# One power per pair of norms, the router ahead of gain and shift, and routing in two groups, in a vision tower block

### What does this kernel compute?

```python
h = layernorm(tokens @ W) * gamma                        # x: 8 images, 256 patches each, 256 features
h = concat([cls_tok, h], axis=1)                         # 257 rows per image, 2056 in all
h = h + attention(layernorm(h), w_qkv, w_out, b_out)     # 16 heads of 16, rotary
def ffn(x):                                              # called with layernorm(h)
    xn = (x - mean(x)) * rsqrt(var(x) + 1e-5) * gamma + beta
    probs = softmax(einsum('btd,ed->bte', xn, router_w) / 1.5)   # 8 experts
    w, idx = top_k(probs, 2)
    y_e = silu(xn @ W1[e]) @ W2[e]                       # 256 -> 1024 -> 256
    return sum over the two experts of w * y_e, + x
out = h + ffn(layernorm(h))
```

### What was edited?

The patch norm and the post norm raise one product to the power -1/2 for the second norm's scale in place of two powers one after the other; the post norm signals the scale before it makes what the residual needs. The rows are transposed and multiplied by the router as soon as they are normalised: the gain is folded into the router's weights `r_t`, and `r_shift`, the product of `beta` and the router, is added to the logits; gain and shift of the rows themselves follow on GpSimd. Routing is done in two groups of tiles: the ten of batches 0 to 4 at steps k = 73 to 80, the other seven behind the last step. The lists hold row numbers in two values instead of three, in a multiplication of their own; the three parts of the routing weights are multiplied on VectorE, not GpSimd, and gathered in a second multiplication. Five more 1 MB weight loads leave at steps 52 to 68. Steps of the class row stand one or two later.

```diff
+GROUPS = ((0, 10), (10, 17))
...
-                step.done(pool.tensor_tensor(out=v2, in0=r1, in1=r1, op=ALU.mult))
                 pool.wait_ge(g_stats, j + 1)
-                step.done(pool.tensor_tensor(out=v2, in0=mv[:, 1, par, :, 1], in1=v2, op=ALU.mult))
-                step.done(power(v2, v2))
-                step.done(pool.tensor_tensor(out=s2, in0=v2, in1=r1, op=ALU.mult))
+                step.done(pool.tensor_tensor(out=v2, in0=mv[:, 1, par, :, 1], in1=v2, op=ALU.add))
+                step.done(pool.tensor_tensor(out=s2, in0=v2, in1=mhalf[:, :], op=ALU.pow))
...
-            def post_norm_(stats, t, p, n, ready):
+            def post_norm_(stats, t, p, n, ready, base):
 
                 mu, var = stats
-                r, v2, sx, nx, br, nb, nm = (t[0:p, m, 0:n] for m in range(7))
+                r, sx, nx, br, nb, nm = (t[0:p, m, 0:n] for m in (0, 2, 3, 4, 5, 6))
+                step.done(pool.tensor_scalar(sx, var, 1.0 + EPS, EPS * EPS, ALU.mult, ALU.add))
+                step.done(pool.tensor_tensor(out=sx, in0=sx, in1=mhalf[0:p, 0:n], op=ALU.pow))
+                step.done(pool.tensor_scalar(nm, mu, -1.0, None, ALU.mult))
+                pool.tensor_tensor(out=nx, in0=nm, in1=sx, op=ALU.mult).then_inc(ready, 1)
                 step.done(power(r, var))
-                step.done(pool.tensor_tensor(out=v2, in0=var, in1=r, op=ALU.mult))
-                step.done(pool.tensor_tensor(out=v2, in0=v2, in1=r, op=ALU.mult))
-                step.done(power(v2, v2))
-                step.done(pool.tensor_scalar(nm, mu, -1.0, None, ALU.mult))
-                step.done(pool.tensor_tensor(out=sx, in0=v2, in1=r, op=ALU.mult))
-                step.done(pool.tensor_tensor(out=nx, in0=nm, in1=sx, op=ALU.mult))
                 step.done(pool.tensor_tensor(out=nb, in0=nm, in1=r, op=ALU.mult))
-                pool.tensor_scalar(br, r, 1.0, None, ALU.add).then_inc(ready, 1)
+                pool.tensor_scalar(br, r, 1.0, None, ALU.add).then_inc(base, 1)
...
             def scale_xn(i):
-                pool.wait_ge(u2_ready, 2 * i + 2)
+                _, full, _, n = m_of("xnt", i)
+                pool.wait_ge(full, n + 1)
...
-            for k in range(2):
-                half = slice(17 * k, 17 * k + 17)
-                pool.wait_ge(wp_ready, k + 1)
-                for n in range(3):
-                    pool.tensor_tensor(out=vals[:, half, 3 + n, :], in0=vals[:, half, 2, :],
-                                       in1=wpart[:, n, half].unsqueeze(2).to_broadcast([P, 17, SLOTS]),
-                                       op=ALU.mult).then_inc(wv_ready, 1)
...
+                if s % 4 == 0 and 0 <= (k - 8 * (B - 2) - 4) // 4 < len(MID):
+                    e = MID[(k - 8 * (B - 2) - 4) // 4]
+                    sp.wait_ge(setup_dve, 5)
+                    sp.wait_ge(u_stats, B)
+                    sp.wait_ge(g_ready, B)
+                    sp.dma_start(w2_sb[:, e, :, :], w2_v[:, e, :, :]).then_inc(w_mid_in, 16)
...
-                    for e in range(EARLY.start):
+                    for e in range(MID.start):
...
+                step.done(dve.tensor_copy(r_turn[:, :, :], bank[2][:, 0:KC * E].rearrange("p (k e) -> p k e", k=KC)))
+                dve.tensor_tensor(out=r_t[:, :, :], in0=bank[2][:, KC * E:2 * KC * E].rearrange("p (k e) -> p k e", k=KC),
+                                  in1=r_turn[:, :, :], op=ALU.mult).then_inc(setup_dve, 1)
+                dve.tensor_copy(oq[:, 0, :], bank[3][:, 0:KC * P]).then_inc(setup_dve, 1)
...
-                dve.tensor_copy(lgt[:, 2 * i:2 * i + 2, :], m[:, 0:2 * E].rearrange("p (t e) -> p t e", t=2)).then_inc(free, 1)
+                dve.tensor_tensor(out=lgt[:, 2 * i:2 * i + 2, :], in0=m[:, 0:2 * E].rearrange("p (t e) -> p t e", t=2),
+                                  in1=r_shift[:, :].unsqueeze(1).to_broadcast([P, 2, E]), op=ALU.add).then_inc(free, 1)
...
+            def top_two(n):
+
+                t0, t1 = GROUPS[n]
+                nt = t1 - t0
+
+                def wide(ap):
+                    return ap[:, t0:t1].unsqueeze(2).to_broadcast([P, nt, E])
+
+                pr, tm, d = prob[:, t0:t1, :], tmp8[:, 0, t0:t1, :], desc[:, t0:t1, :]
+                step.done(dve.tensor_reduce(out=col[0][:, t0:t1], in_=lgt[:, t0:t1, :], op=ALU.max, axis=AX.X))
+                dve.tensor_tensor(out=tm, in0=lgt[:, t0:t1, :], in1=wide(col[0]), op=ALU.subtract).then_inc(ro_d, 1)
+                dve.wait_ge(ex_ready, n + 1)
+                step.done(dve.tensor_reduce(out=col[0][:, t0:t1], in_=pr, op=ALU.add, axis=AX.X))
+                step.done(dve.reciprocal(col[1][:, t0:t1], col[0][:, t0:t1]))
+                step.done(dve.tensor_tensor(out=pr, in0=pr, in1=wide(col[1]), op=ALU.mult))
+                for k in range(2):
...
+                dve.tensor_tensor(out=mask[:, t0:t1, :], in0=tm, in1=wide(tab[:, T_VALID:T_VALID + 17]),
+                                  op=ALU.mult).then_inc(mask_ready, 1)
...
+            def count(n):
+
+                t0, t1 = GROUPS[n]
+                dve.wait_ge(rank_ready, 2 * n + 2)
+                flat = lambda ap: ap[:, :, :].rearrange("p e t -> p (e t)")
+                step.done(dve.tensor_copy(tot[n][:, :, :], bank[1][:, E * t0:E * t1].rearrange("p (t e) -> p e t", e=E)))
+                step.done(dve.tensor_tensor_scan(flat(cum[n]), tab[:, T_RESET + E * t0:T_RESET + E * t1], flat(tot[n]), 0.0,
+                                                 ALU.mult, ALU.add))
+
+            def ranks(n):
+
+                t0, t1 = GROUPS[n]
+                nt = t1 - t0
+                rk = rank[:, :, t0:t1]
+                step.done(dve.tensor_tensor(out=tot[n][:, :, :], in0=cum[n][:, :, :], in1=tot[n][:, :, :], op=ALU.subtract))
+                if n == 1:
+                    step.done(dve.tensor_tensor(out=tot[1][:, :, :], in0=tot[1][:, :, :],
+                                                in1=cum[0][:, :, t0 - 1:t0].to_broadcast([P, E, nt]), op=ALU.add))
+                step.done(dve.tensor_tensor(out=posn[:, t0:t1, :], in0=bank[0][:, E * t0:E * t1].rearrange("p (t e) -> p t e", e=E),
+                                            in1=tot[n][:, :, :].rearrange("p e t -> p t e"), op=ALU.add))
+                step.done(dve.tensor_tensor(out=tmp8[:, :, t0:t1, :], in0=sel[:, :, t0:t1, :],
+                                            in1=posn[:, t0:t1, :].unsqueeze(1).to_broadcast([P, 2, nt, E]), op=ALU.mult))
+                step.done(dve.tensor_reduce(out=rk, in_=tmp8[:, :, t0:t1, :], op=ALU.add, axis=AX.X))
+                if n == 1:
+                    step.done(dve.tensor_scalar(rank[:, :, 16], rank[:, :, 16], tab[:, T_INV:T_INV + 1], None, ALU.add))
+                step.done(dve.tensor_copy(rnki[:, :, t0:t1], rk))
+                step.done(dve.tensor_scalar(poa[:, :, t0:t1], rnki[:, :, t0:t1], 7, None, ALU.logical_shift_right))
+                step.done(dve.tensor_scalar(pop[:, :, t0:t1], rnki[:, :, t0:t1], P - 1, None, ALU.bitwise_and))
+                step.done(dve.tensor_copy(poaf[:, :, t0:t1], poa[:, :, t0:t1]))
+                step.done(dve.tensor_copy(popf[:, :, t0:t1], pop[:, :, t0:t1]))
+
+            def rows_of(n):
+
+                t0, t1 = GROUPS[n]
+                for k in range(2):
+                    dve.tensor_tensor(out=ohp[:, 17 * k + t0:17 * k + t1, :],
+                                      in0=popf[:, k, t0:t1].unsqueeze(2).to_broadcast([P, t1 - t0, P]),
+                                      in1=tab[:, T_I128:T_I128 + P].unsqueeze(1).to_broadcast([P, t1 - t0, P]),
+                                      op=ALU.is_equal).then_inc(oh_ready, 1)
...
+                if k == AT_TOP:
+                    for b in range(GROUPS[0][1] // 2):
+                        taken(dve, "lg", b)
+                    top_two(0)
+                if k == AT_COUNT:
+                    count(0)
+                    ranks(0)
+                if k == AT_ROWS:
+                    rows_of(0)
...
+            top_two(1)
+            count(1)
+            ends = [cum[n][:, :, t1 - t0 - 1] for n, (t0, t1) in enumerate(GROUPS)]
+            step.done(dve.tensor_tensor(out=ntl[:, 3, :], in0=ends[0], in1=ends[1], op=ALU.add))
+            step.done(dve.tensor_tensor(out=big17[:, :, :], in0=ntl[:, 3, :].unsqueeze(2).to_broadcast([P, E, 17]),
+                                        in1=tab[:, T_J128:T_J128 + 17].unsqueeze(1).to_broadcast([P, E, 17]), op=ALU.is_gt))
+            step.done(dve.tensor_reduce(out=ntl[:, 0, :], in_=big17[:, :, :], op=ALU.add, axis=AX.X))
+            step.done(dve.tensor_tensor_scan(ntl[:, 1, :], tab[:, T_VALID:T_VALID + E], ntl[:, 0, :], 0.0, ALU.mult, ALU.add))
+            step.done(dve.tensor_tensor(out=ntl[:, 2, :], in0=ntl[:, 1, :], in1=ntl[:, 0, :], op=ALU.subtract))
+            ranks(1)
+
+            step.done(dve.tensor_tensor(out=tmp8[:, :, :, :], in0=sel[:, :, :, :],
```

(160 more changed lines are left out.)

241 lines of the change are left out of this document (92 added, 149 removed).

### What did one profiled run look like?

How to read it: one execution, slowest core, us unless ns; L and a number is a source line. 1 busy time by engine, 2 the same in 40 slices (tenths; PEclk the granted TensorE clock), 3 DMA queues, 4 the chain that set the end, 5 groups by cost and what they waited for, 6 DMA issues and landing times.

```text
span 654.2 us, 12800 instructions
## 1 busy us (share of the span) xinstructions
PE 569.8 (87%) x4565; PEld 460.5 (70%) x4566; DVE 301.5 (46%) x612; ACT 211.8 (32%) x343; POOL 302.3 (46%) x432
## 2 busy tenths in 40 slices
PE   2878999999999979883136999999999999999993
PEld 2755566666666645442125999999999999999992
DVE  7445486888777886331794222322222223222210
ACT  2522354766556654441101221122122112211220
POOL 3384354577575630354073344444444444444422
PEclk9987799999999998886567999999999999999998
DMA  8500000010110100109981122122212222222221
GB/s 224 170 2 1 3 3 3 3 35 4 34 35 3 36 31 7 34 5 403 364 265 33 25 42 40 32 33 40 40 32 32 40 40 32 35 37 40 32 24 16
DMA packets 27090, 37.71 MB, mean 58 GB/s; under 512 B 2712, under 2 KB 22960, under 8 KB 27056
## 3 DMA queue, kind: packets, MB, share of 16 engines
q1 hardware_dynamic: 18400, 25.25, 11.5%
q0 software_dynamic: 7680, 10.49, 10.0%
q10 hardware_dynamic: 976, 1.51, 0.9%
HBM read 27.39 MB, written 9.58 MB: 57 GB/s over the span
## 4 chain that ended last, share of the span: by engine, by line
PE 79%; DVE 9%; POOL 4%; issue 3%; ACT 2%; DMA 1%; SPq 1%; POOLq 0%; DVEq 0%; ACTq 0%
PE m_ps L1238 24%; PE s_ps L1238 22%; PE o_ps L1238 17%; PE st_ps L1238 13%; DVE mx L942 2%; PE o_ps L1541 1%; DVE vals L1178 1%; DVE ohp L1180 1%; DMA xin<-x 1%; PE m_ps L1394 1%; ACT xt L698 1%; SPq L413 1%; PE m_ps L1340 1%; DMA xg<-xn_rows,g_idx 0%; PE m_ps L1349 0%
## 5 line engine op out<-in xcount | busy, mean ns | idle before, releaser
L660 POOL DMA_INDIRECT out<-yb,s_idx x40 | 75.6, 1890 | 101.2 <-DVE yb L1219 99.7
L942 DVE TENSOR_REDUCE mx<-s_ps 128x4 f32<-128x1024 f32 x64 | 77.9, 1218 | 60.5 <-PE s_ps L1238 60.4
L753 ACT ACTIVATE pt<-st_ps 128x1024 f32<-128x1024 f32 x64 | 65.5, 1024 | 70.9 <-PE st_ps L1238 70.8
L1238 PE MATMUL s_ps<-kr,qm 32*128 32x256 f32 x512 | 79.2, 430 | 10.3 <-DVE mx L942 10.3
L1238 PEld LDWEIGHTS s_ps<-xgt,w1c 128*128 128x128 f32 x640 | 76.3, 196 | 1.9 <-ACT xgt L851 0.9
L1238 PE MATMUL s_ps<-xgt,w1c 128*128 128x128 f32 x640 | 76.6, 279 | 0.5 <-ACT xgt L851 0.5
L1238 PE MATMUL st_ps<-qm,km 32*128 32x256 f32 x512 | 75.2, 412 | 1.9 <-ACT pt L753 1.9
L1238 PEld LDWEIGHTS st_ps<-xgt,w1c 128*128 128x128 f32 x640 | 74.5, 192 | 2.0 <-ACT xgt L851 1.0
L1238 PE MATMUL st_ps<-xgt,w1c 128*128 128x128 f32 x640 | 74.8, 275 | 0.7 <-ACT xgt L851 0.7
L1238 PE MATMUL o_ps<-w_sb,ht 128*128 x320 | 72.4, 379 | 0.0
L1238 PE MATMUL m_ps<-w_sb,ht 128*128 x320 | 72.4, 379 | 0.0
(11 more groups left out here) (247 smaller groups left out, 813.7 us busy)
## 6 DMA issues: line engine op xcount, KB each, us to landing
w_sb<-w SPq DMA_DIRECT2D x16, 1024.0 KB, 11.9
out<-h SPq DMA_DIRECT2D x8, 256.0 KB, 2.5
xn_rows<-xn SPq DMA_DIRECT2D x8, 256.0 KB, 2.6
xin<-x SPq DMA_DIRECT2D x8, 128.0 KB, 4.6
xin<-x ACTq DMA_DIRECT2D x8, 128.0 KB, 5.9
wq_raw<-w_qkv SPq DMA_DIRECT2D x1, 768.0 KB, 6.6
xg<-xn_rows,g_idx POOLq DMA_INDIRECT x40, 2.8
out<-yb,s_idx POOLq DMA_INDIRECT x40, 4.1
```

The costliest lines, as they stand in the source:

```text
L660: pool.indirect_dma_start(out[:, :], bass.IndirectOffsetOnAxis(s_idx[:, par, :], 0), yb[:, par, :], None, compute_op=ALU.add).then_inc(y_a ...
L753: act.activation(pt[:, n % 4, :, :, :].rearrange("p r t q -> p (r t q)"), st_ps[:, :], ACT.Exp, scale=1.0 / HD ** 0.5).then_inc(exp_done, 1)
L942: dve.tensor_reduce(out=mx[:, i % 2, :, col0:col0 + 2], in_=s_ps[:, :].rearrange("p (r t k) -> p t r k", r=2, t=2), op=ALU.max, axis=AX.X) ...
L1238: return pe.matmul(out_, lhs, rhs, start=start, stop=stop)
```

### How long did it take before?

| | value |
|---|---|
| median of 3 runs | 653.43 us |
| the profiled execution's own time | 656.02 us |
| its span | 654.2 us |
| TensorE matmul busy | 569.8 us (87%) |
| VectorE busy | 301.5 us (46%) |
| ScalarE busy | 211.8 us (32%) |
| GpSimd busy | 302.3 us (46%) |
| TensorE busy from 300 to 340 us | 7.5 of 40 us |
| TensorE busy from 400 to 654 us | 243.7 of 254 us |

### What was predicted before the run?

The prediction took a chain of small dependent operations from the last statistics to the first expert matmul (49.9 us) as the bound. 6 + 3 + 11 - 3.5 = 16.5 us saved, from 653.4 to about 637 us, range 630 to 646.

### Did it help?

Slower: a run takes 2.1% more time than it did.

The changed kernel takes 666.96 us, the median of 4 runs (663.16 to 669.27), against 652.65 us (650.08 to 656.19, 4 runs) of the kernel before: ratio 1.021, 95% interval 1.0141 to 1.0279. It is slower by 2.1%, where 637 us was forecast; the interval lies wholly above 1. The profiled execution took 669.27 us, its span is 667.2 us.

The account below looks back on a forecast made before the run.

Parts of the forecast that it names:

- That nothing changes ahead of the last statistics: Attention up to the last batch's statistics: early tiles fill mostly idle VectorE time, shorter norms help; nothing counted either way.
- The early group: Routing of ten early tiles ahead of the last statistics: some 10 us of VectorE work, mostly in idle time, counted as nothing.
- last statistics to logits: Norm and router after the last statistics: one power, gain and shift moved behind the transposes; 12.1 to 6 us, 6 saved.
- logits to positions: Top two, ranks and positions: seven tiles instead of seventeen, each operation from 0.31 to some 0.23 us; 3 us saved.
- positions to gather list: Making the lists: products without GpSimd's company, shorter one-hot rows, fewer columns; 19.3 to 8.5 us, 11 us saved.
- gather list to first expert matmul: Six weight products of 0.82 us on VectorE, gathered by TensorE before the first tile; 5.1 to about 8.5 us, 3.5 lost.
- The counter-case: Early tiles and five early weight loads delay attention 10 us, weight products stay at 1.95 us; all but 4 us lost, 650 us.
- The 0.91 for faster: Chance given to the whole kernel being faster by over 1%; within 1% got 0.07, slower 0.02.

### Why was the prediction wrong?

I had forecast 637 us: 16.5 us less on the chain from the last batch's statistics to the first expert matmul, and nothing won or lost elsewhere. That chain did get shorter, by 12.4 us; the statistics that start it came 27.3 us later.

**Main cause.** The change moved the transposes one step and the router logits two steps earlier in the attention pipeline. TensorE, VectorE and ScalarE hand each other the small products through two PSUM banks in a fixed turn, so this put the logits into the bank of the k projection and the next output projection into the bank of the logits, whose copy stood last in VectorE's step. In three passes TensorE waited 1.1 us on the first and 2.3 us on the second, in a fourth 1.2 and 1.3 us, and in all four it then ran the output projection in 3.8 instead of 1.9 us, at half clock; a fifth pass waited 1.4 us at full clock. Together they made the stretch from step 16 to 63 of the pipeline 23.1 us longer. Putting only these steps back, with all else of the change kept, took the kernel from 667.0 to 633.4 us, against 651.6 us of the kernel before, run beside it. Moving only the 0.14 us copy ahead of the four instructions of its step took it to 649.4 us.

**That nothing changes ahead of the last statistics: this step failed.** I had counted "nothing either way" for everything in front of the last batch's statistics, and had looked only at whether VectorE had idle time for the early tiles. The statistics came 27.3 us later (328.4 instead of 301.1 us). In the profile of the kernel before, TensorE was busy 39.7, 40.0 and 38.6 us in three stretches of 40 in attention, at a granted clock of 1.00. Attention was TensorE-bound with almost no slack, so a wait that the new order put into it was likely to show in full. The profile showed that, and the order of bank uses can be read in the two kernels. I did not read the two together.

**The early group.** I had called the VectorE work of some 10 us on the ten early tiles mostly idle time and put it at nothing. That term was wrong too. In the changed kernel the stretch from the last maximum to the last statistics is 8.2 us longer than before: the last output projection waited 2.78 us for a logits copy that stood behind the group's top two (copy at 320.05, projection at 320.27 us), ran in 3.73 us, and count and ranks, 3.0 us, followed ahead of the statistics. With the transposes and logits put back the stretch is 39.4 us, as in the kernel before, but even there the group stands in the way: the addition behind the last output projection waits 2.7 us for its top two, and count and ranks hold the statistics back by 3.0 us. No run has the steps put back and the group moved, so what it costs there on balance is not shown. In the changed kernel as it was, moving the group behind the statistics gave 663.6 us; together with the copy moved it gave 649.3 us, no better than the 649.4 of the copy alone. What it freed in front (5.9 and 4.8 us) it mostly cost behind (3.9 and 4.0 us).

**The forecast terms.** The chain fell into four terms. They hold roughly, and each can be read in the changed kernel:

| term | before | forecast | after |
|---|---|---|---|
| last statistics to logits | 12.1 | 6 | 9.5 |
| logits to positions | 13.4 | 10.4 | 11.1 |
| positions to gather list | 19.3 | 8.5 | 8.6 |
| gather list to first expert matmul | 5.1 | 8.5 | 8.2 |

The sum was to save 16.5 us and saved 12.4. The lists, the largest term, and the new cost of the weight products came out as estimated. The norm was mis-sized by 3.5 us. For 2.3 us of that the place is known: GpSimd's first two instructions of the last norm took 1.34 and 1.84 us, where the same two took 0.19 and 0.71 us with the early group moved behind the statistics. Beside the slow ones VectorE was making the ten early tiles' one-hot rows.

**What was left out and helped.** Up to step 16 the changed kernel gains 4.0 us. One power instead of two in the patch norm may be the reason, but no run takes it alone, and five kernels that are the same up to there reach step 16 at 95.2 to 99.6 us, against 103.5 in the one profile of the kernel before: all are earlier, by an amount that one execution does not fix. The expert stage shows 1.9 us less, not explained. With the steps put back the profiled span is 21.0 us below that of the kernel before: 5.6 at the start, 1.2 in attention, 0 in the tail, 12.2 on the forecast stretch, 2.0 in the experts.

**The counter-case.** I had named early tiles and early weight loads that hold up attention by 10 us, with weight products that stay at 1.95 us, for 650 us at worst. Its sum does not come out: 10 us and six products at 1.95 instead of 0.82 us are 16.8 us, as much as the 16.5 us to be won, so it should have read some 654 us. The place was near, the mechanism was mostly not. The loads do nothing that shows: the slowing starts near 140 us, while the first of them leaves at 244.7 us, and it is gone, with them still in place, when the steps are put back. The early tiles do hold up the last statistics, but most of the loss lies in attention, before they run. The 0.91 for faster had no bank in it.

**By a page.** The Trainium skill, "TensorE: Matmul & The Clock Gate", section "A second HAM failure mode: psum-queue depth-cycling", describes a kernel whose TensorE idles briefly between groups of matmuls while it cycles through PSUM banks, and so swings between half and full clock. The trace agrees: 1.00 before, 0.91 on average after, and within the first affected pass 1.00 until 142 us, 0.50 from 145 to 149 and 1.00 again from 150 us.

### What carries over to other kernels?

When a diff moves a step in a pipeline whose buffers take turns, write down the order of bank uses before and after, and for each use the reader of the use that last held its bank and what stands ahead of that reader in its engine's program. An earlier step is not a freer one: here a copy of 0.14 us at the wrong place in its step cost 17.6 us. Where TensorE is full and at full clock, price a new wait as the wait plus the slow matmuls that can follow it.

### What did the runs show of the hardware that I had not expected?

A short wait can cost more than itself, but not every one does. With the logits copy moved to the front of its step, four passes were left with a single wait of 1.1 to 1.2 us on the k projection's bank; in the first the granted clock was 0.68 from 143 to 147 us, and the output projections took 3.08, 3.10, 3.11 and 2.35 us instead of 1.89. With waits of 1.1 and 2.3 us it was 0.50 and 3.78 us. Against that, a wait of 1.40 us in the fifth pass of the changed kernel left the projection at 1.99 us, and the kernel before waited 1.05 and 1.28 us, 4 us apart, at a granted clock of 1.00 and fell to 0.50 only behind a third wait of 1.31 us (247 to 249 us). So the length of one wait does not settle it.

A tiny GpSimd instruction took several times as long beside a large VectorE one. The same two instructions on 128x2 elements, first in the changed kernel beside VectorE's comparison of 1,280 elements (GpSimd's timeline):

```profile
328.76 1.34 POOL L582 TENSOR_SCALAR rp<-mv 128x2 f32<-128x2 f32 x1 [11.47 <-DVE mv L901]
330.18 1.84 POOL L583 TENSOR_TENSOR rp<-rp,mhalf 128x2 f32<-128x2 f32 x1
```

and with the early group moved behind the statistics, beside VectorE instructions of 0.24 us:

```profile
320.28 0.19 POOL L582 TENSOR_SCALAR rp<-mv 128x2 f32<-128x2 f32 x1 [5.51 <-DVE mv L901]
320.56 0.71 POOL L583 TENSOR_TENSOR rp<-rp,mhalf 128x2 f32<-128x2 f32 x1
```

The Trainium skill, "SBUF — State Buffer", section "SBUF: two separate sides", says that a VectorE instruction with two SBUF inputs and a GpSimd instruction that reads SBUF share a pair of ports: the one that starts first holds the pair for its whole length, and the other waits. The rows agree: the slow instructions end at 330.1 and 332.0 us, and VectorE's two comparisons, with two SBUF inputs each and 2.86 us together, ran from 328.59 to 331.45 us.
